# Extra identity matmuls on TensorE from the end of the expert stage to the start of the attention

## The edit

A new helper issues a given number of matmuls, each with the identity as its stationary operand and 512 float32 columns of `xnT` as the moving one. Their bank is read by nobody. It is called four times: with 24 behind the last tile of the expert stage (in `build_ffn`, so in both calls of it), with 9 ahead of the first transposes of the front, with 30 behind its last projection, and with 5 at its end. The data that the kernel computes are as before.

```diff
+def keep_clock(nc, c, bank, xnT, count):
+    for _ in range(count):
+        nc.tensor.matmul(bank[:], c["ident"][:], xnT[:, 0, 0:512], start=True, stop=True)
 ...
@@ build_ffn, TensorE
                     grouped(pe, group)
                     turn_h(GROUPS - 1, RING - 1)
                     down(GROUPS - 1, RING - 1, offset(GROUPS - 1, RING - 1))
+                    keep_clock(nc, c, ps_up[0][0], xnT, 24)
 ...
@@ attention_front, TensorE
+                keep_clock(nc, c, turned[1][1], xnT, 9)
                 for group in range(4):
                     turn(group)
                     if group:
                         project(group - 1)
                 project(3)
+                pe.wait_ge(copied, 8)
+                keep_clock(nc, c, turned[1][1], xnT, 30)
 
                 pe.wait_ge(g_ready, 1)
 ...
                 last.then_inc(g_turned, 1)
                 nc.tensor.matmul(ps_sum[0][:, 0:UNITS * N8], c["le"][:], tab["g"][:], start=True, stop=True)
                 nc.tensor.matmul(ps_sum[1][:, 0:UNITS * N8], c["gt"][:], tab["g"][:], start=True, stop=True).then_inc(sums_done, 1)
+                keep_clock(nc, c, turned[0][1], xnT, 5)
```

## What the kernel has to compute

```python
x = L0_attn_hidden_states                      # 8 x 256 tokens, width 256
x = x + 0.5 * _L0_ffn_ref(_layernorm(x), gate_w, w1, w2, w3)      # 8 experts, top 2
x = x + _L0_attn_ref(_layernorm(x), W_qkvz, W_ba, ...)
x = x + 0.5 * _L0_ffn_ref(_layernorm(x), gate_w, w1, w2, w3)      # the same FFN again
# inside the attention, ahead of its scan over the sequence:
ba = hidden_states @ W_ba
...
g = -jnp.exp(A_log) * jax.nn.softplus(a + dt_bias)
beta = jax.nn.sigmoid(b)
```

## Where the time went without the edit

| What | Value |
|---|---|
| Median of three runs | 2922.49 us (2917.46 to 2924.52) |
| The profiled execution, its own time | 2920.82 us |
| Its span in the trace | 2919.1 us |
| TensorE busy | 2688.0 us, 92% of the span |
| VectorE / ScalarE / GpSimd busy | 1930.2 / 1394.6 / 679.9 us |
| Mean granted TensorE clock | 0.962 of full |
| Granted clock, 460 to 470 us and 470 to 480 us | 1.00 and 0.99 |
| Granted clock, 480 to 490 us and 490 to 500 us | 0.50 and 0.50 |
| Granted clock, 500 to 510 us and 510 to 520 us | 0.64 and 0.70 |
| Granted clock, 520 to 530 us and 530 to 540 us | 0.62 and 0.83 |
| Granted clock, 540 to 580 us | 1.00 |
| TensorE busy within 490 to 500, 500 to 510, 510 to 520 us | 7.00, 10.00, 0.61 us |

### Its profile

The page is one execution under the profiler, slowest core; times in us unless marked ns, Lnnn a source line. Parts: engine busy times, 40 slices in busy tenths (PEclk is TensorE's granted clock), DMA queues, the critical chain, the costliest instruction groups (busy, mean ns, idle before and its releaser), DMA issues. The chain is left out here.

```text
span 2919.1 us, 58298 instructions
## 1 busy us (share of the span) xinstructions
PE 2688.0 (92%) x19346; PEld 1992.1 (68%) x19347; DVE 1930.2 (66%) x3648; ACT 1394.6 (48%) x4441; POOL 679.9 (23%) x937
## 2 busy tenths in 40 slices
PE   4899997558999999999999999999999995899997
PEld 4566665335777777777777777777777774566665
DVE  5122222799999999999999999999977544322221
ACT  0111111435766667666666676676765551111111
POOL 0222221331232231321322322222221101122221
PEclk7999998889999999999999999999999996799999
DMA  4133322355645555555554554554653313132322
GB/s 164 46 81 101 78 52 56 117 172 181 194 146 165 178 159 168 164 164 165 161 178 149 172 165 158 179 163 153 185 142 94 101 55 126 28 91 72 102 65 47
DMA packets 378409, 374.79 MB, mean 128 GB/s; under 512 B 213360, under 2 KB 293744, under 8 KB 378160
## 3 DMA queue, kind: packets, MB, share of 16 engines
q1 hardware_dynamic: 363184, 351.08, 38.6%
q0 software_dynamic: 14976, 20.46, 4.3%
HBM read 234.87 MB, written 138.67 MB: 128 GB/s over the span
## 5 line engine op out<-in xcount | busy, mean ns | idle before, releaser
L548 PE MATMUL f_ps_up<-f_wbuf,f_xgT 128*128 x1248 | 499.8, 544 | 5.2 <-issue 3.2
L643 DVE TENSOR_TENSOR f_h<-f_h,f_ps_up 128x448 f32<-128x448 f32 x156 | 96.9, 621 | 471.6 <-ACT f_h L617 471.6
L617 ACT ACTIVATE f_h<-f_ps_up 128x448 f32<-128x448 f32 x156 | 84.8, 543 | 635.6 <-PE f_ps_up L548 635.6
L548 PEld LDWEIGHTS f_ps_up<-f_wbuf,f_xgT 128*128 128x128 f32 x1248 | 231.4, 192 | 189.5 <-issue 185.0
L1641 DVE SCALAR_TENSOR_TENSOR at_qk<-at_bank,at_taps_qk,at_qk 128x510 f32<-128x510 f32 (+2 forms) x384 | 281.9, 744 | 36.0 <-ACT at_qk L1512 26.9
L1641 DVE SCALAR_TENSOR_TENSOR at_vT<-at_bank,at_taps_v,at_vT 128x510 f32<-128x510 f32 (+2 forms) x384 | 280.4, 744 | 36.3 <-ACT at_vT L1519 27.3
L1314 PE MATMUL at_bank<-xnT,at_w_qk 128*128 128x512 f32 x512 | 254.6, 621 | 25.1 <-DVE at_qk L1641 21.5
L1890 POOL TENSOR_SCALAR at_small<-at_small 128x4 f32<-128x4 f32 x64 | 15.8, 247 | 1119.3 <-ACT at_squares L1546 1119.3
L515 POOL DMA_INDIRECT sums<-f_y,f_row_of x78 | 123.7, 1586 | 584.1 <-DVE f_y L654 579.4
L570 PE MATMUL f_ps_y<-f_wbuf,f_hT 128*128 x1092 | 248.8, 379 | 1.6 <-DVE f_hT L647 1.6
L1339 PE MATMUL at_bank<-at_w_vz,xnT 128*128 128x256 f32 x1024 | 243.5, 381 | 7.3 <-DVE at_vT L1641 7.2
(11 more groups left out here) (231 smaller groups left out, 5626.6 us busy)
## 6 DMA issues: line engine op xcount, KB each, us to landing
f_wbuf<-in_L_ffn_w_dram SPq DMA_DIRECT2D x48, 896.0 KB, 6.9
at_steps_e<-steps_kept SPq DMA_DIRECT2D x64, 512.0 KB, 6.7
mt_kept<-at_mt_made SPq DMA_DIRECT2D x64, 512.0 KB, 4.1
pt_kept<-at_pt_made SPq DMA_DIRECT2D x64, 512.0 KB, 3.1
at_mt<-mt_kept SPq DMA_DIRECT2D x64, 512.0 KB, 4.0
at_pt<-pt_kept SPq DMA_DIRECT2D x64, 512.0 KB, 4.6
ks_kept<-at_ks_made SPq DMA_DIRECT2D x64, 256.0 KB, 2.7
qk_kept<-at_qk SPq DMA_DIRECT2D x64, 256.0 KB, 2.7
```

What stands on the lines that cost most here:

```text
L548: last = te.matmul(ps_up[hf][w][:, 0:MH], xgT[b][:, k, :], wbuf[:, bass.ds(off + (w * WSIZE + k * M + hf * MH), MH)], start=(k == 0), stop ...
L643: v.tensor_tensor(part, part, ps_up[hf][1][:, 0:MH], ALU.mult).then_inc(h_ready, 1)
```

## Expected

TensorE mostly waits, but at 0.50 to 0.70 of its clock it bounds the front. Attention about 21 us late, less 1 to 2 us in its first projection, plus 6 us at the end: about 26 us, so 2948 us (2938 to 2957).

## On the chip

The edit cost 0.7% of the run time.

The changed kernel took 2941.37 us (median of four runs, 2939.83 to 2945.33) against 2922.23 us before (with a fourth run of it): ratio 1.007, 95% interval 1.0052 to 1.0087, so 19 us slower, between 15 and 25. The profiled execution took 2942.21 us, with a span of 2940.5 us against 2919.1.

A forecast was written before the change was run, and what follows sets the result against it.

The forecast's parts named there:

- The price of a call: Each new matmul call on 512 float32 columns leaves two records and costs some 0.86 us; 24 calls take about 20.6 us.
- strongest way to a faster kernel: A call costs one record, 0.43 us, nearly all fit into the waits: about 2917 us; faster by over 0.3% 0.04.
- The start of the front: Behind the first experts, 24 calls bring TensorE to the meeting at 495.8 us; the front starts 14 us later.
- The front itself: Transposes and projections run at full clock in some 11 us, not 18.5; the front wins back 4 to 5 us.
- The 30 calls: Behind the front's last projection, they hold TensorE until about 545.5 us, 12 us beyond the gates.
- The sums, the 5 calls and the first projection: Front's end: sums save 1 to 2 us, 5 calls add as much; attention's first projection gives back 1 to 2.
- The end: The second experts' 24 calls end at 2924.9 us, where the span was over at 2919.1 us: 6 us more.
- The sum: Whole kernel: all terms together about 26 us slower, so 2948 us.

## Review

### Why the prediction was right, and the one term that was too large

**The main cause.** The new matmuls last longer than the waits they were put into, and what follows on TensorE waits for them. Between the first experts and the attention the 24 calls made the engines meet 9.4 us later and the 30 calls held the transposes of g for 11.9 us; at the end of the kernel the second experts' 24 calls ran 6.1 us past the old end. Against this 27.4 us the full clock gave back 4.6 us in the front (7.7 from its first transposes to the end of its projections, less 3.1 by which the 9 calls outlast the wait for the norm) and 1.7 us in the attention's first projection. With 15 calls for 30 the kernel took 2931.3 us, with 13 for 24 behind the first experts 2935.0, with none behind the second 2935.0, and with all four counts cut 2909.7, where the changed kernel took 2941.4 and the one before 2922. When its own calls are cut, each of the three losses is gone in the trace: the stages of the first two are back to within 0.1 us of before, and the tail is 1.4 us shorter than before.

**The price of a call.** The prediction put it at 0.86 us for two records; the 24 calls took 20.76 us, 0.865 each. The Trainium skill says in "FP8 and Floating Point Precision", section "TensorE Precision Notes", that a true float32 matmul makes four passes through the array. The trace agrees: as an estimate from that page, with one column a cycle assumed, four times 512 columns at the granted 2.4 GHz are 0.853 us. The prediction's strongest way to a faster kernel was a call of one record, 0.43 us, so that nearly all of them would fit; it fell with the 20.76 us of the first 24.

**The start of the front: mis-sized.** The prediction took the end of the issue of the load back, 481.9 us, as the time at which the engines would have met without the calls, and so made the front 14 us late. It was late by 9.4 us. The step that failed is the one that names who came last to the meeting: that was GpSimd, whose drain took 6.42 us and ended at 486.5 us, and the first 11 us of the calls ran in its shadow. With 13 calls in place of 24 the two drains ended at the same 488.2 us and the delay was gone. In the trace of before, VectorE's idle time ahead of the front's first instruction is put down to TensorE's sequencer, and that name did not tell which engine was late; the drains did.

**The front itself: right.** The prediction had the front win back 4 to 5 us by its clock; it won back 4.6 us, with the clock at 1.00 from the first transposes on. Transposes and projections took 10.8 us (507.93 to 518.77), where 11 were foreseen and the kernel before took 18.5; 0.9 us of that difference is a wait for VectorE that fell away, not clock.

**The 30 calls: right.** They were to hold the transposes of g for 12 us after VectorE had g ready; they held them for 11.9 us.

**The sums, the 5 calls and the first projection: right.** Faster sums and the 5 calls behind them were to cancel; that stage came out 0.3 us longer. The attention's first projection gave back 1.7 us, where 1 to 2 were foreseen.

**The end: right, with some luck.** The second experts' 24 calls were to end 6 us after the old end of the span; the tail grew by 6.1 us. But the old end was taken from a trace in which the last store of rows had waited for the one ahead of it; against the run without these calls, whose store did not wait, the tail is 7.5 us longer.

**The sum.** 26 us were forecast (2948 us) and the profiled pair shows 21.4 in these stages; the difference is the 4.5 us by which the start of the front was put too late. The medians differ by 19 us (2941.4 us); single executions of one kernel differ by 5 to 11 us, and in the traces stages without any call move by 3 to 4.

### What to carry to other kernels

Work that is to fill a wait has a budget: the length of that wait after the change, read at its end from whoever comes last, not from the first engine seen to be idle. Price one call from a row of the same type and width, at the clock it will run at, and count its records; float32 here cost two records, 0.865 us for 512 columns. A helper put into a function that is called twice also runs where it has nothing to fill: here, at the very end of the kernel.

### What the runs showed of the hardware that was not expected

GpSimd's drain took between 6.419 and 6.427 us at the end of both expert stages in every trace (before, changed, and all four experiments), while the drains of SyncE took 0.12 us at most, those of VectorE 0.52 us and those of ScalarE 0.62 us. In the kernel before it set the meeting behind the first experts. What it does in that time no run shows.

The clock can fall behind short gaps: in the run with all four counts cut (13 and none, 5, 15, 2) TensorE was busy for 8.05 of the 10 us from 490 us, with no gap named longer than 1.77 us, and the granted clock went to 0.85 there and 0.64 in the next 10 us, that is, to the lower level for part of both, though TensorE was busy for all of the second 10 us. With 9 calls, and 10.00 us busy in the same stretch of the run with 13 calls behind the first experts, it stayed at 1.00.
